# Five MLP up products placed in the last slots of the attention unit in front of it

## The chip, the cores and the metric

The kernel runs on one core of a Trainium2 chip. The metric is the device time of one execution in microseconds (us), the median of the runs shown. The engines are TensorE (PE in the profile, its weight loads PEld), VectorE (DVE), ScalarE (ACT), GpSimd (POOL) and SyncE (SP), which issues nearly all DMAs.

## What is computed

Two transformer layers with cross attention, in float32, on a batch of 4 sequences of 512 rows and width 512, with 16 heads of 32:

```python
# layer 0
x = x + out(attention(split(ln1(x) @ w_qkv + b_qkv), causal_or_given_mask)) 
x = x + out(attention(ln2(x) @ w_q + b_q, ctx @ w_kv + b_kv, mask))
x = x + gelu(ln3(x) @ w1 + b1) @ w2 + b2          # width 512 -> 2048 -> 512
# layer 1
x = x + out(attention(ln1(x) @ q_w, ctx @ k_w, ctx @ v_w, key_mask))
x = x + gelu(ln2(x) @ fc_w + fc_b) @ proj_w + proj_b
```

The attention is softmax(scores x scale, masked) @ v, per head. The float32 products are made of three matmuls each on rounded parts: high x high, high x low, low x high.

## The kernel before, in words

**Units.** The work is cut into 20 units of one batch element each: 0 to 3 self attention, 4 to 7 cross attention, 8 to 11 the first MLP, 12 to 15 attention over keys, 16 to 19 the second MLP (`KINDS`, L24). `ENDS` (L26) are units 7 and 15, the attention units with an MLP behind them.

**Slots.** An attention unit has 16 slots, one for each group of four heads and row tile of 128 (`QUADS`, L17). In a slot TensorE (`attention_slot`, L857) makes four score products, the values of the quad two slots back (L840), four item turns (the transposes of probabilities of the quad before, L802), each followed by a quarter of the slot's linear products (`linear`, L845), then every fourth slot the turn of the reciprocals (L810) and, where `tile_in` (L88) names one, the turn of a row tile (L794). VectorE masks the scores and takes row minima (L974, L996; L990 alone in units 12 to 15), ScalarE takes exponentials (L1162) and copies transposed items out of the bank (L1156). On every engine all instructions stand in one order written out by hand; semaphores join the engines.

**Linear products in slots.** `jobs_in` (L70) names them: slots 0 to 5 the unit's own q and k products, 6 to 9 the out products of the unit in front, 10 to 15 the first v, k and q products of the next. A product is 12 matmuls of 128x512: four steps of `three` (L697). In the units of `ENDS` slots 10 to 15 have none (L82). ScalarE copies a product out of the bank (`evict`, L1135) as the first thing of its next slot.

**Tiles.** The next unit's row tiles are loaded by SP, their statistics taken on VectorE (L932), normalised on POOL (`normalise_tile`, L584), turned on TensorE in slots 6 to 9, staged by ScalarE (L1131), rounded on POOL (`tile_high`, L594) and their low part taken on VectorE one slot later (`tile_low`, L936).

**Weights.** `w_hi` and `w_lo` have four slots of 512x512 in four pieces. A piece is fetched into one of four raw buffers, rounded by ScalarE (`weight_high`, L1180), and its low part taken by VectorE or POOL (`weight_low`). `weight_high` waits for the last job that used the slot (`slot_use`, L407). `SLOT_ORDER` (L30) is the order of the four; `highs_in` (L102) places the pieces of the next set in slots 2 to 5 and 6 to 13 of an ending unit: the first half of down (slot 2) first, then slots 1 and 0, the up weights. Slot 3 holds the out weights until the out products are done; then it takes the second half of down, with its low parts on POOL.

**Turn-over.** After an ending unit TensorE (`turn_over`, L872) makes values, then four item turns each followed by an up product (0 to 3) of the next unit, the turn of the reciprocals, the last values, up products 4 and 5, the four out products, up products 6 and 7; then `mlp_unit` (L894) starts with the first down product, which needs the second half of the down weights (L775) from its fifth step and each hidden part in turn (L776). On ScalarE (L1234) each item copy is followed by a gelu (`hidden`, L1188) out of the bank and a rounded copy (`hidden_high`, L1198); the rounding of slot 3 stands between the hidden parts 5 and 6. POOL's turn-over (L645) has the spread, the low parts of slot 3 and four additions of the bias; SP's (L520) four stores of the unit's output, each with a load of the next residual.

Of the kernel before, what the change touches and what calls it, by code (L numbers as in the profile page):

```python
# [8 lines left out]
KT = D // P  # L9
# [11 lines left out]
RAW = 4  # L21
# [72 lines left out]

# [7 lines left out]
def highs_in(u, s):  # L102

    own = set_of(u)
    if u in OPENS:
        return [(own, 3, s - 2)] if 2 <= s < 2 + KT else []
    if u == B:
        return [(own, 3, s - 14)] if s >= 14 else []
    if u == B + 1:
        return [(own, 3, s + 2)] if s < 2 else []  # L110
    if u == B - 1 or u in ENDS:
        n = own + 1
        if 2 <= s < 2 + KT:
            return [(n, 2, s - 2)]
        if 6 <= s < 14:
            return [(n, 1 - (s - 6) // KT, (s - 6) % KT)]
    return []


class Plan:  # L120


    def __init__(self):
# [36 lines left out]
        for chain in CHAINS:  # L160
# [35 lines left out]
        on_dve = on_pool = 0  # L196
        for i, order in enumerate(SLOT_ORDER):
# [27 lines left out]
def xattn_program(nc, ins, out):  # L225
# [53 lines left out]
    with ctx:  # L279
# [77 lines left out]
        ctx_hi = sem("ctx_hi")  # L357
        ctx_lo = sem("ctx_lo")
        h_hi = sem("h_hi")
        h_lo = sem("h_lo")  # L360
# [45 lines left out]

        def slot_use(i, slot):  # L407

            u = {1: B - 1, 2: 2 * B - 1, 7: 3 * B - 1, 8: 4 * B - 1}.get(i, 2 * B + i - 3 if i < 7 else 4 * B + i - 9)
            if attends(u):  # L410
                return [("q", u, 3), ("k", u, 3), ("v", u, 3), ("o", u, 3)][slot]
            if i == 7:
                return [("u", u, UP + 3), ("u", u, 2 * UP - 1), ("d", u, 2 * TT - 1), ("d", u, 2 * TT - 1)][slot]
            return [("u", u, 3), ("u", u, UP - 1), ("d", u, TT - 1), ("d", u, TT - 1)][slot]

# [29 lines left out]
        def _(sp):  # L445
# [124 lines left out]
        def _(pool):  # L570
# [6 lines left out]
            def weight_low(piece):  # L577
                _, slot, kt = piece
                n = piece_no[piece]
                pool.wait_ge(w_hi_done, n + 1)  # L580
                nc.gpsimd.tensor_tensor(w_lo[:, slot, kt, :], w_raw[:, n % RAW, :], w_hi[:, slot, kt, :].bitcast(f32),
                                        ALU.subtract).then_inc(w_lo_done["pool"], 1)
# [111 lines left out]
        def _(pe):  # L694
# [19 lines left out]
            def qk_part(key, kt):  # L714
# [3 lines left out]
                if kt == 0:  # L718
# [3 lines left out]
                c = slice(j * P, (j + 1) * P)  # L722
                end = three(bank(plan.bank_of[key]), (w_hi[:, which, kt, c], w_lo[:, which, kt, c]),
                            (yT_hi[buffer][:, kt, :], yT_lo[buffer][:, kt, :]), kt == 0, kt == KT - 1)
# [3 lines left out]
            def v_part(key, kt):  # L728
                _, u, t = key
                tiles, buffer = ("l", y_buffer(u)) if KINDS[u // B] == "self" else ("e", 1)  # L730
                if kt == 0:
                    bank_clear(key)
                    weights_ready(set_of(u), 2)
                    pe.wait_ge(x_lo, x_no[tiles, u, t] + 1)
                ts = slice(t * P, (t + 1) * P)
                end = three(bank(plan.bank_of[key]), (yT_hi[buffer][:, kt, ts], yT_lo[buffer][:, kt, ts]),
                            (w_hi[:, 2, kt, :], w_lo[:, 2, kt, :]), kt == 0, kt == KT - 1)
                if kt == KT - 1:
# [13 lines left out]

            def up_job(u, m):
                key = ("u", u, m)
                part, m = divmod(m, UP)
                bank_clear(key)
                if m % KT == 0:
                    weights_ready(set_of(u, part), m // KT)
                if part == 0 and m == 0:
                    pe.wait_ge(x_lo, x_no["l", u, TT - 1] + 1)  # L760
                buffer = y_buffer(u)
                c = slice((m % KT) * P, (m % KT + 1) * P)
                for kt in range(KT):
                    end = three(bank(plan.bank_of[key]), (w_hi[:, m // KT, kt, c], w_lo[:, m // KT, kt, c]),
                                (yT_hi[buffer][:, kt, :], yT_lo[buffer][:, kt, :]), kt == 0, kt == KT - 1)
                end.then_inc(a_done, 1)

            def down_job(u, part, t):
# [3 lines left out]
                for m in range(UP):  # L772
                    if t == 0:
                        if m % KT == 0:
                            weights_ready(set_of(u, part), 2 + m // KT)  # L775
                        pe.wait_ge(h_lo, UP * (2 * mlp_of(u) + part) + m + 1)  # L776
                    end = three(bank(plan.bank_of[key]), (hT_hi[:, m, ts], hT_lo[:, m, ts]),
                                (w_hi[:, 2 + m // KT, m % KT, :], w_lo[:, 2 + m // KT, m % KT, :]),
                                m == 0, m == UP - 1)
                end.then_inc(d_done, 1)  # L780
# [64 lines left out]
            def linear(u, s, quarter):  # L845

                jobs = jobs_in(u, s)
                for i in range(quarter * len(jobs), (quarter + 1) * len(jobs)):
# [3 lines left out]
                    elif key[0] == "v":  # L852
                        v_part(key, kt)
                    else:
                        qk_part(key, kt)
# [16 lines left out]
            def turn_over(u):  # L872
# [7 lines left out]
                for g in range(G):  # L880
                    item_turn(G * (end - 1) + g)
                    up_job(n, g)
                reciprocal_turn(NG * (body_of(u) + 1) - 1)
                values(end - 1)
                for m in (4, 5):
                    up_job(n, m)
                pe.wait_ge(norm_done, NG * (body_of(u) + 1))
                for t in range(TT):
                    for kt in range(KT):
                        out_part(("o", u, t), kt)  # L890
                for m in (6, 7):
                    up_job(n, m)

# [34 lines left out]
        def _(dve):  # L928
# [12 lines left out]
            def weight_low(piece):  # L941
                _, slot, kt = piece
                n = piece_no[piece]
                dve.wait_ge(w_hi_done, n + 1)
                nc.vector.tensor_tensor(w_lo[:, slot, kt, :], w_raw[:, n % RAW, :], w_hi[:, slot, kt, :].bitcast(f32),  # L945
                                        ALU.subtract).then_inc(w_lo_done["dve"], 1)
# [175 lines left out]
        def _(act):  # L1122
# [12 lines left out]
            def evict(key):  # L1135
                what, u, i = key
                act.wait_ge(a_done, a_no[key] + 1)
                body = body_of(u)
                src = bank(plan.bank_of[key])
                if what == "v":  # L1140
# [39 lines left out]
            def weight_high(piece):  # L1180
                i, slot, kt = piece
                n = piece_no[piece]
                if i and kt == 0:
                    wait_job(act, slot_use(i, slot))
                act.wait_ge(w_loaded[n % RAW], 16 * (n // RAW + 1))
                nc.scalar.activation(w_hi[:, slot, kt, :], w_raw[:, n % RAW, :], ACT.Copy).then_inc(w_hi_done, 1)  # L1186

            def hidden(u, m):  # L1188
# [3 lines left out]
                if n >= PROBS:  # L1192
                    act.wait_ge(h_lo, n - PROBS + 1)
                c = UP * half_of(u, m // UP) + m % UP
                nc.scalar.activation(h32[:, m % PROBS, :], bank(plan.bank_of[key]), ACT.Gelu_apprx_tanh,  # L1195
                                     bias=vec(hidden_bias[u // B], c)).then_inc(a_free, 1)

            def hidden_high(u, m):  # L1198
                act.wait_ge(a_free, a_no["u", u, m] + 1)
                if m == UP:  # L1200
# [150 lines left out]
```

## Time and profile before

| | |
|---|---|
| median of 3 runs | 2156.64 us (2156.00 to 2157.33) |
| the profiled execution, own time | 2156.41 us |
| its span, first to last instruction | 2154.6 us |
| TensorE busy | 97% of the span |
| ScalarE, VectorE, POOL busy | 70%, 59%, 25% |
| mean granted TensorE clock | 0.997 of full speed |

The trace is of one execution. Times in it count from the first instruction. A matmul's end is modelled, so starts are read rather than durations; "idle before" is the time in which an engine had nothing to run, with the engine that ended it. The first end (unit 7, slots 0 to 15) runs from 842.40 to the first up product at 955.37, the second (unit 15) from 1675.67 to 1783.16.

### The profile page before, as it was taken

How to read it: one execution, taken by the hardware profiler on the slowest of the kernel's cores; microseconds unless marked ns; L12 is line 12 of the kernel's file. 1: busy time of each engine (PE TensorE's matmuls, PEld its weight loads, DVE VectorE, ACT ScalarE, POOL GpSimd, SP SyncE). 2: the span in 40 equal slices, each digit the busy share in tenths (PEclk: the TensorE clock that was granted, in tenths of full speed). 3: DMA queues.
4: the chain of work that ended last, by engine and by line, in shares of the span. 5: the costliest groups of instructions: out<-in, count | busy, mean ns of one | idle time of the engine just before them, and what ended most of it. 6: DMA issues, size and time to landing. Idle time of an engine off the chain costs nothing.

```text
span 2154.6 us, 43550 instructions
## 1 busy us (share of the span) xinstructions
PE 2089.8 (97%) x16769; PEld 1594.5 (74%) x16769; DVE 1277.6 (59%) x2497; ACT 1498.9 (70%) x3364; POOL 539.4 (25%) x537
## 2 busy tenths in 40 slices
PE   4999999999999999979999999999999989999999
PEld 3667777767777777758888887677777767888887
DVE  4888888898888888962332325454646562323322
ACT  3888888898898889973442335898989894434422
POOL 3202121031323222206143253120203112351420
PEclk9999999999999999999999999999999999999999
DMA  5000102021111111123213134100102022232131
GB/s 172 12 2 9 53 6 85 16 84 45 60 60 50 50 50 60 41 64 118 98 59 118 37 112 162 37 26 21 61 16 76 11 90 89 69 103 98 59 96 42
DMA packets 73717, 135.53 MB, mean 63 GB/s; under 512 B 8252, under 2 KB 8872, under 8 KB 73512
## 3 DMA queue, kind: packets, MB, share of 16 engines
q1 hardware_dynamic: 71784, 129.59, 18.6%
q10 hardware_dynamic: 1728, 3.15, 0.5%
q8 instruction: 136, 2.23, 0.4%
q14 instruction: 69, 0.57, 0.1%
HBM read 111.73 MB, written 20.97 MB: 62 GB/s over the span
## 4 chain that ended last, share of the span: by engine, by line
PE 87%; DVE 6%; ACT 4%; issue 2%; POOL 0%; DMA 0%; ACTq 0%; SPq 0%; DVEq 0%; POOLq 0%
PE psum L698 18%; PE psum L699 18%; PE psum L700 18%; PE psum L802 14%; PE psum L825 8%; PE psum L840 7%; PE psum L794 2%; DVE probs L974 2%; DVE probs L996 2%; ACT probs L1162 1%; ACT pT L1156 1%; ACT xin L1131 1%; PE psum L810 1%; DVE w_lo L945 0%; DVE encT_lo L939 0%
## 5 line engine op out<-in xcount | busy, mean ns | idle before, releaser
L1162 ACT ACTIVATE probs<-probs,rowmin 128x512 f32<-128x512 f32 x768 | 550.6, 721 | 18.5 <-DVE rowmin L996 17.2
L1156 ACT ACTIVATE pT<-psum 128x512 f32<-128x512 f32 x768 | 450.4, 594 | 113.0 <-PE psum L802 108.8
L802 PE MATMUL psum<-ident,probs 128*128 128x128 f32 x3072 | 468.6, 277 | 13.9 <-ACT pT L1156 13.8
L802 PEld LDWEIGHTS psum<-ident,probs 128*128 128x128 f32 x3072 | 363.3, 141 | 133.2 <-issue 52.4
L974 DVE SCALAR_TENSOR_TENSOR probs<-psum,mask 128x2048 f32<-128x2048 f32 x128 | 293.2, 2290 | 130.4 <-PE psum L825 129.7
L996 DVE CUSTOM_DVE_ANT_0 probs<-probs,maskadd 128x512 f32<-128x512 f32 x512 | 342.9, 712 | 3.3
L1195 ACT ACTIVATE probs<-psum,vecs 128x512 f32<-128x512 f32 x128 | 89.0, 695 | 342.6 <-PE psum L700 342.6
L840 PEld LDWEIGHTS psum<-pT,v_sb 128*32 128x32 f32 x6144 | 157.2, 110 | 152.8 <-issue 84.1
L1023 DVE TENSOR_TENSOR hT_lo<-probs,hT_hi 128x512 fp32r<-128x512 f32 x128 | 92.9, 735 | 272.2 <-ACT hT_hi L1204 272.2
L990 DVE CUSTOM_DVE_ANT_0 probs<-psum,maskadd 128x512 f32<-128x512 f32 x256 | 164.1, 684 | 105.9 <-PE psum L825 105.3
L825 PE MATMUL psum<-k,q 32*128 32x512 f32 x1536 | 219.8, 642 | 5.3 <-ACT k L1148 3.1
L958 DVE TENSOR_TENSOR res<-psum,res 128x512 f32<-128x512 f32 x112 | 76.9, 687 | 248.9 <-PE psum L700 248.6
L840 PE MATMUL psum<-pT,v_sb 128*32 128x128 f32 x6144 | 209.0, 277 | 8.3 <-ACT pT L1156 8.1
L1186 ACT ACTIVATE w_hi<-w_raw 128x512 fp32r<-128x512 f32 x208 | 125.5, 629 | 107.6 <-DMA w_raw<-in_L_xattn_w 28.7
L605 POOL COPY rspread<-rinv 128x512 f32<-128x512 f32 x48 | 40.0, 834 | 638.7 <-DVE rinv L1005 617.4
L698 PE MATMUL psum<-w_hi,hT_hi 128*128 128x512 f32 x512 | 199.3, 389 | 0.0
L700 PE MATMUL psum<-w_hi,hT_lo 128*128 128x512 f32 x512 | 199.2, 389 | 0.0
L699 PE MATMUL psum<-w_lo,hT_hi 128*128 128x512 f32 x512 | 199.2, 389 | 0.0
L698 PE MATMUL psum<-encT_hi,w_hi 128*128 128x512 f32 x448 | 192.5, 430 | 6.1 <-DVE encT_lo L939 6.1
L698 PE MATMUL psum<-yT_hi,w_hi 128*128 128x512 f32 x448 | 193.6, 432 | 0.0
L699 PE MATMUL psum<-encT_lo,w_hi 128*128 128x512 f32 x448 | 176.3, 394 | 0.0
L700 PE MATMUL psum<-encT_hi,w_lo 128*128 128x512 f32 x448 | 176.3, 394 | 0.0
(79 smaller groups left out, 3541.5 us busy)
## 6 DMA issues: line engine op xcount, KB each, us to landing
w_raw<-in_L_xattn_w SPq DMA_DIRECT2D x80, 256.0 KB, 3.1
resid<-res SPq DMA_DIRECT2D x64, 256.0 KB, 2.0
xin<-resid SPq DMA_DIRECT2D x64, 256.0 KB, 4.8
res<-resid SPq DMA_DIRECT2D x64, 256.0 KB, 3.5
w_raw<-in_L_xattn_proj_w SPq DMA_DIRECT2D x40, 256.0 KB, 2.8
w_raw<-in_L_xattn_fc_w SPq DMA_DIRECT2D x40, 256.0 KB, 4.1
xin<-in_ctx SPq DMA_DIRECT2D x32, 256.0 KB, 4.9
xin<-in_x SPq DMA_DIRECT2D x16, 256.0 KB, 4.2
```

Of the source, the lines that this page charges most:

```text
L698: mm(dst, lhs[0], rhs[0], start=first, stop=False)
L699: mm(dst, lhs[0], rhs[1], start=False, stop=False)
L700: return mm(dst, lhs[1], rhs[0], start=False, stop=last)
L802: end = nc.tensor.transpose(dst[:, kt * P:(kt + 1) * P], probs[:, n % PROBS, kt * P:(kt + 1) * P], ident[:, :])
L825: mm(bank(SCORE + g), q32[h, j, qt * P:(qt + 1) * P], k32[h, j, :], start=True, stop=True)\
L840: end = mm(psum[HD * g:HD * (g + 1), AV, qt * P:(qt + 1) * P], v_sb[:, body % 2, kt, c:c + HD], pT[:, g, kt, :], start=kt == 0, stop=kt == ...
L974: nc.vector.scalar_tensor_tensor(out=probs[:, half:half + G, :], in0=psum[:, SCORE:SCORE + G, :], scalar=-SCALE, in1=mask[:, s % TT, :].un ...
L990: nc.vector.tensor_tensor_reduce(out=probs[:, n % PROBS, :], in0=bank(SCORE + g), in1=maskadd[:, u % 2, :], scale=-SCALE, scalar=3.0e38, o ...
L996: nc.vector.tensor_tensor_reduce(out=probs[:, n % PROBS, :], in0=probs[:, n % PROBS, :], in1=maskadd[:, s % TT, :], scale=1.0, scalar=3.0e ...
L1156: nc.scalar.activation(pT[:, n % G, :, :].rearrange("p k q -> p (k q)"), psum[:, TRANS + e % 2, :], ACT.Copy)\
L1162: nc.scalar.activation(probs[:, n % PROBS, :], probs[:, n % PROBS, :], ACT.Exp, bias=rowmin[:, c:c + 1], scale=-1.0, accum_out=rowsum[:, c ...
L1186: nc.scalar.activation(w_hi[:, slot, kt, :], w_raw[:, n % RAW, :], ACT.Copy).then_inc(w_hi_done, 1)
```

## The change

In an ending unit the up products 0 to 4 of the MLP unit behind it are made in slots 10 to 14, one in each. ScalarE copies each out of the bank into a buffer of the input tiles (`xin`) in its next slot, after a wait for the last row tile's low part; in the turn-over the gelu of these five reads that copy. For this the row tiles are turned in slots 5 to 8, and the order of the weights of the sets behind an ending unit is by role: the first half of the up weights in slots 2 to 5, the second in 6 to 9, the first half of down in 10 to 13. Each piece still goes to the place in `w_hi` that came free at that time (`HELD` says where each role lies). In the turn-over, halves of products 5 and 6 follow the four item turns, product 7 follows the last values, and the down product follows the out products at once. SP waits for five rounded hidden parts before it loads the tiles of the next MLP unit.

```diff
-SLOT_ORDER = [[2, 1, 0, 3] if i in (1, 2, 8) else [0, 1, 2, 3] for i in range(SETS)]
+ROLE_ORDER = [[2, 1, 0, 3] if i == 1 else [0, 1, 2, 3] for i in range(SETS)]
+HELD = [[0, 1, 2, 3]] * 2 + [[2, 1, 0, 3]] * 6 + [[0, 1, 2, 3]] * 5
+EARLY = 5
...
+    n = u + 1
     if u in ENDS:
-        return []
-    n = u + 1
+        return [("u", n, s - 10)] if s < 10 + EARLY else []
...
-    return ("l", n, s - 6) if 6 <= s < 10 else None
+    first = 5 if u in ENDS else 6
+    return ("l", n, s - first) if first <= s < first + TT else None
...
-        if 2 <= s < 2 + KT:
-            return [(n, 2, s - 2)]
-        if 6 <= s < 14:
-            return [(n, 1 - (s - 6) // KT, (s - 6) % KT)]
+        if 2 <= s < 2 + 3 * KT:
+            return [(n, ROLE_ORDER[n][(s - 2) // KT], (s - 2) % KT)]
...
-            ups(u + 1, 0, 6)
+            ups(u + 1, EARLY, UP)
             for t in range(TT):
                 job(("o", u, t), 7 - t % 2)
-            ups(u + 1, 6, UP)
...
+                if u - 1 in ENDS:
+                    sp.wait_ge(h_hi, 2 * UP * mlp_of(u) + EARLY)
                 if u + 1 < UNITS:
                     for t in range(TT):
                         load_tile(("l", u + 1, t))
...
+            def up_part(key, kt):
+                _, u, i = key
+                part, m = divmod(i, UP)
+                if kt == 0:
+                    bank_clear(key)
+                    if m % KT == 0:
+                        weights_ready(set_of(u, part), m // KT)
+                    if i == 0:
+                        pe.wait_ge(x_lo, x_no["l", u, TT - 1] + 1)
...
                 for g in range(G):
                     item_turn(G * (end - 1) + g)
-                    up_job(n, g)
+                    for kt in (0, 1) if g % 2 == 0 else (2, 3):
+                        up_part(("u", n, EARLY + g // 2), kt)
                 reciprocal_turn(NG * (body_of(u) + 1) - 1)
                 values(end - 1)
-                for m in (4, 5):
-                    up_job(n, m)
+                up_job(n, UP - 1)
                 pe.wait_ge(norm_done, NG * (body_of(u) + 1))
                 for t in range(TT):
                     for kt in range(KT):
                         out_part(("o", u, t), kt)
-                for m in (6, 7):
-                    up_job(n, m)
...
             def evict(key):
                 what, u, i = key
                 act.wait_ge(a_done, a_no[key] + 1)
+                src = bank(plan.bank_of[key])
+                if what == "u":
+                    act.wait_ge(x_lo, x_no["l", u, TT - 1] + 1)
+                    nc.scalar.activation(xin[:, i, :], src, ACT.Copy).then_inc(a_free, 1)
+                    return
...
             def hidden(u, m):
...
+                if early(u, m):
+                    act.wait_ge(a_free, a_no[key] + 1)
+                    nc.scalar.activation(h32[:, m % PROBS, :], xin[:, m, :], ACT.Gelu_apprx_tanh,
+                                         bias=vec(hidden_bias[u // B], c)).then_inc(early_done, 1)
+                    return
```

Left out are the places where `w_hi[:, slot]` became `w_hi[:, HELD[i][slot]]`, the renaming of `slot_use` to `replaced`, and `hidden_high`, which waits on `early_done` for the five.

## Rows read from the trace of the kernel before

**Rows 1.** The page: busy time of the engines, and the last chain by engine.

```profile
PE 2089.8 (97%) x16769; PEld 1594.5 (74%) x16769; DVE 1277.6 (59%) x2497; ACT 1498.9 (70%) x3364; POOL 539.4 (25%) x537
...
PE 87%; DVE 6%; ACT 4%; issue 2%; POOL 0%; DMA 0%; ACTq 0%; SPq 0%; DVEq 0%; POOLq 0%
```

**Rows 2.** Busy table: stretch, us; then PE, PEld, DVE, ACT, POOL busy, clock, DMA.

```profile
863.13:869.90 6.77, 6.77 (x70) 4.87 (x69) 6.08 (x13) 6.18 (x15) 0.00 (x0) 1.00 0.14 40
906.27:913.47 7.20, 7.20 (x74) 5.37 (x73) 6.67 (x12) 6.63 (x17) 0.61 (x1) 1.00 0.25 73
460.39:468.93 8.54, 7.53 (x73) 5.31 (x73) 8.47 (x17) 8.43 (x22) 3.46 (x4) 1.00 0.15 57
913.47:943.07 29.60, 21.92 (x285) 14.55 (x284) 29.46 (x53) 27.80 (x67) 1.59 (x2) 1.00 0.36 108
943.07:955.37 12.30, 8.60 (x94) 6.25 (x93) 9.05 (x21) 8.96 (x22) 0.61 (x1) 0.77 0.07 23
955.37:975.45 20.08, 20.08 (x122) 16.39 (x121) 4.72 (x7) 10.70 (x17) 0.00 (x0) 0.97 0.00 1
975.45:986.33 10.88, 10.88 (x49) 9.01 (x48) 2.77 (x4) 1.32 (x2) 0.00 (x0) 1.00 0.29 85
1746.38:1775.45 29.07, 22.21 (x285) 14.58 (x285) 20.44 (x54) 28.96 (x71) 1.23 (x2) 1.00 0.35 110
1775.45:1783.16 7.71, 5.72 (x93) 4.05 (x93) 3.73 (x11) 6.93 (x19) 0.00 (x0) 1.00 0.10 34
```

**Rows 3.** ScalarE's copies of v products out of the bank, all of them.

```profile
L1143 ACT ACTIVATE v_sb<-psum x48: 584/598/626, 46.1 to 1675.8; 128x512 f32<-128x512 f32 x48
```

**Rows 4.** VectorE's timeline, first end: start, us, instruction, idle before.

```profile
907.55 2.29 DVE L974 SCALAR_TENSOR_TENSOR probs<-psum,mask 128x2048 f32<-128x2048 f32 x1 [0.49 <-PE psum L825]
...
910.50 0.69 DVE L939 TENSOR_TENSOR yT_lo<-xin,yT_hi 128x512 fp32r<-128x512 f32 x1
...
946.44 2.28 DVE L974 SCALAR_TENSOR_TENSOR probs<-psum,mask 128x2048 f32<-128x2048 f32 x1
...
971.84 0.75 DVE L1016 SCALAR_TENSOR_TENSOR ctxT_lo<-ctx,vecs,ctxT_hi 128x512 fp32r<-128x512 f32 x1 [0.19 <-ACT ctxT_hi L1178]
```

**Rows 5.** TensorE's timeline, first end: waits of slot 15, first out, first down.

```profile
946.08 1.86 PE L840 MATMUL psum<-pT,v_sb 128*32 128x128 f32 x32 [1.87 <-ACT pT L1156]
...
952.86 1.81 PE L840 MATMUL psum<-pT,v_sb 128*32 128x128 f32 x32 [1.65 <-ACT pT L1156]
...
975.45 0.39 PE L698 MATMUL psum<-w_hi,ctxT_hi 128*128 128x512 f32 x1
...
991.77 0.39 PE L698 MATMUL psum<-w_hi,hT_hi 128*128 128x512 f32 x1
```

**Rows 6.** TensorE's timeline, second end: reciprocals, fifth up product, first out.

```profile
1795.60 0.60 PE L810 MATMUL psum<-ident,rspread 128*128 128x128 f32 x4
...
1797.14 0.50 PE L698 MATMUL psum<-yT_hi,w_hi 128*128 128x512 f32 x1
...
1802.73 0.39 PE L698 MATMUL psum<-w_hi,ctxT_hi 128*128 128x512 f32 x1
```

**Rows 7.** ScalarE's timeline: table switches, and what follows the out products.

```profile
956.37 1.28 ACT L1195 ACT_TABLE_LOAD   x1
...
958.93 0.69 ACT L1195 ACTIVATE probs<-psum,vecs 128x512 f32<-128x512 f32 x1 [1.28 <-PE psum L700]
...
986.53 2.20 ACT L1186 ACTIVATE w_hi<-w_raw 128x512 fp32r<-128x512 f32 x4 [9.52 <-PE psum L700]
...
992.69 0.63 ACT L1204 ACTIVATE hT_hi<-probs 128x512 fp32r<-128x512 f32 x1
...
1333.95 1.28 ACT L1162 ACT_TABLE_LOAD   x1
...
1336.01 0.73 ACT L1162 ACTIVATE probs<-probs,rowmin 128x512 f32<-128x512 f32 x1 [0.77 <-DVE rowmin L990]
```

**Rows 8.** POOL's timeline, first end: low parts of the second down weights.

```profile
987.25 5.50 POOL L581 TENSOR_TENSOR w_lo<-w_raw,w_hi 128x512 fp32r<-128x512 f32 x4 [32.08 <-ACT w_hi L1186]
```

More of the change, by code:

```diff
@@ L196, in __init__ @@
         on_dve = on_pool = 0
-        for i, order in enumerate(SLOT_ORDER):
+        for i, order in enumerate(ROLE_ORDER):
             for slot in order:
@@ L358, in xattn_program @@
         ctx_lo = sem("ctx_lo")
+        early_done = sem("early_done")
         h_hi = sem("h_hi")
@@ L405, in emptied, with replaced, early, held @@
             return ("k", u - 2, 3) if attends(u - 2) else ("u", u - 2, 2 * UP - 1)
-        def slot_use(i, slot):
+        def replaced(i, role):
             u = {1: B - 1, 2: 2 * B - 1, 7: 3 * B - 1, 8: 4 * B - 1}.get(i, 2 * B + i - 3 if i < 7 else 4 * B + i - 9)
+            role = HELD[i - 1].index(HELD[i][role])
             if attends(u):
-                return [("q", u, 3), ("k", u, 3), ("v", u, 3), ("o", u, 3)][slot]
+                return [("q", u, 3), ("k", u, 3), ("v", u, 3), ("o", u, 3)][role]
             if i == 7:
-                return [("u", u, UP + 3), ("u", u, 2 * UP - 1), ("d", u, 2 * TT - 1), ("d", u, 2 * TT - 1)][slot]
-            return [("u", u, 3), ("u", u, UP - 1), ("d", u, TT - 1), ("d", u, TT - 1)][slot]
+                return [("u", u, UP + 3), ("u", u, 2 * UP - 1), ("d", u, 2 * TT - 1), ("d", u, 2 * TT - 1)][role]
+            return [("u", u, 3), ("u", u, UP - 1), ("d", u, TT - 1), ("d", u, TT - 1)][role]
+        def early(u, m):
+            return u - 1 in ENDS and m < EARLY
+        def held(i, role):
+            return w_hi[:, HELD[i][role]], w_lo[:, HELD[i][role]]
         def wait_job(engine, key):
@@ L577, in weight_low @@
             def weight_low(piece):
-                _, slot, kt = piece
+                i, slot, kt = piece
                 n = piece_no[piece]
                 pool.wait_ge(w_hi_done, n + 1)
-                nc.gpsimd.tensor_tensor(w_lo[:, slot, kt, :], w_raw[:, n % RAW, :], w_hi[:, slot, kt, :].bitcast(f32),
+                nc.gpsimd.tensor_tensor(w_lo[:, HELD[i][slot], kt, :], w_raw[:, n % RAW, :], w_hi[:, HELD[i][slot], kt, :].bitcast(f32),
                                         ALU.subtract).then_inc(w_lo_done["pool"], 1)
@@ L722, in qk_part @@
                 c = slice(j * P, (j + 1) * P)
-                end = three(bank(plan.bank_of[key]), (w_hi[:, which, kt, c], w_lo[:, which, kt, c]),
+                high, low = held(set_of(u), which)
+                end = three(bank(plan.bank_of[key]), (high[:, kt, c], low[:, kt, c]),
                             (yT_hi[buffer][:, kt, :], yT_lo[buffer][:, kt, :]), kt == 0, kt == KT - 1)
@@ L735, in v_part @@
                 ts = slice(t * P, (t + 1) * P)
+                high, low = held(set_of(u), 2)
                 end = three(bank(plan.bank_of[key]), (yT_hi[buffer][:, kt, ts], yT_lo[buffer][:, kt, ts]),
-                            (w_hi[:, 2, kt, :], w_lo[:, 2, kt, :]), kt == 0, kt == KT - 1)
+                            (high[:, kt, :], low[:, kt, :]), kt == 0, kt == KT - 1)
                 if kt == KT - 1:
@@ L751, in out_part, with up_job @@
                     end.then_inc(d_done, 1)
[L753 to L760, printed above, removed]
+            def up_part(key, kt):
[7 more added lines that the diff above has]
+                        pe.wait_ge(x_lo, x_no["l", u, TT - 1] + 1)
                 buffer = y_buffer(u)
                 c = slice((m % KT) * P, (m % KT + 1) * P)
+                high, low = held(set_of(u, part), m // KT)
+                end = three(bank(plan.bank_of[key]), (high[:, kt, c], low[:, kt, c]),
+                            (yT_hi[buffer][:, kt, :], yT_lo[buffer][:, kt, :]), kt == 0, kt == KT - 1)
+                if kt == KT - 1:
+                    end.then_inc(a_done, 1)
+            def up_job(u, m):
                 for kt in range(KT):
-                    end = three(bank(plan.bank_of[key]), (w_hi[:, m // KT, kt, c], w_lo[:, m // KT, kt, c]),
-                                (yT_hi[buffer][:, kt, :], yT_lo[buffer][:, kt, :]), kt == 0, kt == KT - 1)
-                end.then_inc(a_done, 1)
+                    up_part(("u", u, m), kt)
             def down_job(u, part, t):
@@ L776, in down_job @@
                         pe.wait_ge(h_lo, UP * (2 * mlp_of(u) + part) + m + 1)
+                    high, low = held(set_of(u, part), 2 + m // KT)
                     end = three(bank(plan.bank_of[key]), (hT_hi[:, m, ts], hT_lo[:, m, ts]),
-                                (w_hi[:, 2 + m // KT, m % KT, :], w_lo[:, 2 + m // KT, m % KT, :]),
-                                m == 0, m == UP - 1)
+                                (high[:, m % KT, :], low[:, m % KT, :]), m == 0, m == UP - 1)
                 end.then_inc(d_done, 1)
@@ L853, in linear @@
                         v_part(key, kt)
+                    elif key[0] == "u":
+                        up_part(key, kt)
                     else:
@@ L941, in weight_low @@
             def weight_low(piece):
-                _, slot, kt = piece
+                i, slot, kt = piece
                 n = piece_no[piece]
                 dve.wait_ge(w_hi_done, n + 1)
-                nc.vector.tensor_tensor(w_lo[:, slot, kt, :], w_raw[:, n % RAW, :], w_hi[:, slot, kt, :].bitcast(f32),
+                nc.vector.tensor_tensor(w_lo[:, HELD[i][slot], kt, :], w_raw[:, n % RAW, :], w_hi[:, HELD[i][slot], kt, :].bitcast(f32),
                                         ALU.subtract).then_inc(w_lo_done["dve"], 1)
@@ L1137, in evict @@
                 act.wait_ge(a_done, a_no[key] + 1)
+                src = bank(plan.bank_of[key])
[3 more added lines that the diff above has]
+                    return
                 body = body_of(u)
-                src = bank(plan.bank_of[key])
                 if what == "v":
@@ L1183, in weight_high @@
                 if i and kt == 0:
-                    wait_job(act, slot_use(i, slot))
+                    wait_job(act, replaced(i, slot))
                 act.wait_ge(w_loaded[n % RAW], 16 * (n // RAW + 1))
-                nc.scalar.activation(w_hi[:, slot, kt, :], w_raw[:, n % RAW, :], ACT.Copy).then_inc(w_hi_done, 1)
+                nc.scalar.activation(w_hi[:, HELD[i][slot], kt, :], w_raw[:, n % RAW, :], ACT.Copy).then_inc(w_hi_done, 1)
             def hidden(u, m):
@@ L1198, in hidden_high @@
             def hidden_high(u, m):
-                act.wait_ge(a_free, a_no["u", u, m] + 1)
+                if early(u, m):
+                    act.wait_ge(early_done, EARLY * (u // B // 4) + m + 1)
+                else:
+                    act.wait_ge(a_free, a_no["u", u, m] + 1)
                 if m == UP:
```

## The prediction

> **What bounds the kernel now.** The first part of the page and its chain of waits come first: TensorE is busy 97% of the span and 87% of the last chain is its own work [rows 1]. So time comes out only where TensorE stands idle, or runs at its lower clock, and the question is where that is. The table by stretch answers it [rows 2]. One slot of an attention unit that carries a linear product takes 6.77 us and is full of TensorE work; with four more transposes (a row tile, or the reciprocals) it takes 7.20. The ends of units 7 and 15 are different. Their slots 10 to 14 carry no product: 29.60 us with TensorE busy 21.92 and VectorE 29.46, and 29.07 us with TensorE 22.21 and ScalarE 28.96. There VectorE (first end) and ScalarE (second) set the pace. Slot 15 and the turn-over up to the first up product add 12.30 us (TensorE 8.60, granted clock 0.77) and 7.71 us (5.72, clock 1.00). Behind that TensorE is full: eight up products and four out products.
>
> **The slots: a product under them.** A product is 12 matmuls; four in a row take 10.88 us, 2.72 each [rows 2]. Five go into slots 10 to 14. Four such slots at 6.77 and one, slot 12, at 7.20 make 34.28 us, if TensorE sets the pace. Does it? VectorE has 29.46 us of work there less one low part of a tile, which moves to slot 9; ScalarE has 28.96, less the staging of the last tile, plus five copies out of the bank at 0.60 [rows 2, 3], 31.96 at most. Both are under 34.28. The slots grow by 34.28 - 29.60 = 4.68 us and by 34.28 - 29.07 = 5.21 us.
>
> **Slot 15.** In the second end it runs as before, 7.71. In the first, VectorE is late today: the masking of slot 15's scores starts at 946.44, 3.37 us behind the slot's start at 943.07. With VectorE on time it starts 1.28 behind (907.55 for the slot that began at 906.27) [rows 2, 4]. That gives 2.09 back. So the first up product of the turn-over starts 4.68 - 2.09 = 2.59 us and 5.21 us later than before.
>
> **The turn-over.** Before: from the first up product to the point at which the first down product needs the second half of its weights (four of its eight steps, 2.72 us): 20.08 + (991.77 - 975.45 = 16.32) + 2.72 = 39.12 us and (1802.73 - 1783.16 = 19.57) + 16.32 + 2.72 = 38.61 us [rows 2, 5, 6]. After: three up products 8.16; the three item turns between them, 12.44 - 4 x 2.72 = 1.56; reciprocals and values, 1.54; what the two products behind them took over 5.44, 0.15 [rows 6]. Sum 11.41, then four out products 10.88: 22.29. The out products wait for the last context: its low part ended at 972.59 [rows 4], 2.86 ahead of 975.45; with one product (2.72) less in front, 0.14 is left, so I take no wait, and 0 to 1 us as bounds.
>
> **What is late next.** Up products 6 and 7 stood behind the out products and hid a chain. The down half's second weights go where the out weights lie, so ScalarE's rounded copies start 0.20 us after the last out product (986.53 against 986.33); POOL's first low part starts 0.72 later, and the four take 5.50: 6.42 us [rows 2, 7, 8]. Four steps of down cover 2.72 of it now, against 8.16 before. TensorE waits 3.70 us. ScalarE's gelu of products 6 and 7 now also stands behind those copies: 2.20, then two pairs of 0.69 and 0.63, and the low parts, some 6 us after the out products, needed 1.4 us behind the wait: covered. From the first up product: 22.29 + 6.42 = 28.71 us, 10.41 and 9.90 less than before.
>
> Net: 10.41 - 2.59 = 7.82 and 9.90 - 5.21 = 4.69, 12.5 us. Against this stands the clock. In the first end the granted clock is 0.77 in slot 15 and 0.97 behind it [rows 2], which cost 12.30 x 0.23 = 2.8 and 20.08 x 0.03 = 0.6 us, 1.7 for each of the two waits of 1.87 and 1.65 us [rows 5]. The sum of after has the second end's full-clock 11.41, so if the first end's slot 15 falls again, as the same slot does now, 0.5 goes off: 12.0. If it doesn't, 1.1 more comes out of slot 15 and nothing is lost: 13.6. And the new wait of 3.70 us is followed by dense work, twice. Bounds: 0 (the second end's slot 15 idles 2 us with the clock at 1.00) and 1.7 each. The new wait is longer than any of these, so I take 1.7 each, 3.4. **Forecast: 12.0 - 3.4 = 8.6 us off.** The profiled execution is 2156.41 us by its own time (span 2154.6), the median of the runs 2156.64, so the two stand alike: 2147.8.
>
> **Edits that I cost at nothing.** Tiles turned in slots 5 to 8 instead of 6 to 9: 0.43 moves from slot 9 to slot 5, and VectorE's and POOL's parts with it. The last tile's low part in slot 9 ends near 911.2 [rows 4]; the first up step comes over 2 us into slot 10 (913.47), 4 us of cover; without it each us late is a us. On POOL normalising now stands ahead of the spread in slot 4 and no longer in slot 8; the reciprocals turn at the slot's end. The statistics run in slot 3, and SP still issues the loads in slots 1 to 4, ahead of the engines; if a load were late, VectorE and the scores behind it would wait. The new order of the first weights fills the same places in the same slots: no copy more. The held copies in the input tiles block the next unit's four loads and the weight fetches queued behind them on SP until the fifth rounded gelu; but SP's four stores stand ahead, and they wait for the out products, later than that. The gelu reads the copy instead of the bank: the same count. ScalarE's copy of a product waits for TensorE at the start of a slot, with the exponentials behind it and TensorE's item turns behind those; units 0 to 6 do this with their v products at 6.77 where no tile is staged.
>
> **A table load comes onto the path.** ScalarE's change from exp to gelu takes 1.28 us, started right after the copy ahead of it, and is hidden by the first up product [rows 7]. Now it sits between the first and the second item copy, and TensorE needs the second copy some 1.5 us later than the load lets it come, so I cost it at nothing. The gaps behind a load are 1.28 us (put down to TensorE) and 0.77 (put down to VectorE). The Trainium skill (ScalarE: Activation LUTs, What ACT_TABLE_LOAD costs) adds a drain of about 1380 ns to a load of 1283, 2.66 us a switch; by that the sum would be about 1.4 us per end worse. The second gap is shorter than this drain, so here the trace speaks against it.
>
> **The rivals.**
> - *The clock holds.* No low stretch in either place: 2156.4 - 13.6 = 2142.8. For it: 1.00 over the second end. Against: the first end.
> - *ScalarE sets the pace of the slots.* In unit 3 a slot with a copied product, a context part, a weight copy and a staged tile took 8.54, ScalarE 8.43 of it [rows 2]. Less 0.43 for the tile that is 1.34 over 6.77. Slots 11 to 13 of both ends at that: 6 x 1.34 = 8.0, 2155.8, no change. Against: the staging, four instructions, is gone there, and ScalarE's sum leaves 2.3 us.
> - *The table switch costs its gap.* The whole 1.28 behind the load comes onto the path in both ends: 2150.4. This is the case in which the skill's drain would hold.
> - *The change does not do what it says.* Up product 0 waits for tile or weights in slot 10 and the slots stretch until the 8.6 is gone: 2156.4.
> - *Slower: the clock stays low behind the new wait.* The place is the first down products. If all four ran low, work of 8 x 2.72 = 21.8 us would take 43.5 in each end: 2 x (21.8 - 1.7) = 40 us, 2188. It decides from 6 us lost per end (12.0 / 2), 12 us at the low level. Against: each low stretch in the first end ended within its 12.30 us. The Trainium skill (TensorE: Matmul & The Clock Gate, What's actually happening) has the low level as the default that sustained activity releases; by that, dense down products would end it soon.
>
> **How the numbers follow.** Forecast 0.45, clock holds 0.24, ScalarE's pace 0.10, table 0.08, no effect 0.04, slower by the clock 0.05, unseen 0.04. About 0.2%, 4.3 us, is what a measurement of this kernel can tell from no change. Faster: 0.45 + 0.24 + 0.08, a third of ScalarE's case and half of the unseen, 0.82; same 0.11; slower 0.07. The range: 2142.0, a little under the clock's case, to 2153.5, which takes in the table and most of ScalarE's; what is left out is the ends.
>
> **What would show it.** Slots 10 to 14 of both ends at 6.77 and 7.20 with TensorE full; out products 22.3 - 10.9 = 11.4 us behind the first up product, with no wait; a wait of 3.7 us on POOL's low part in the first down product, and clock 0.5 for some us behind it. The forecast is wrong if the slots are over 7 us, if the down wait is missing or twice as long, or if the out products wait for the context.

## The result, and the profile after

The changed kernel takes 2147.45 us (median of 6 runs, 2145.45 to 2150.80), the kernel before 2156.32 in its runs beside it: ratio 0.9964, 95% interval 0.9954 to 0.9974. The profiled execution took 2148.26 us, its span is 2146.5 against 2154.6.

The busy table of the changed kernel, columns as in [rows 2]. The first eight stretches are the first end's slots 10 to 14, slot 15, first up product to first out product, the out products, the first four steps of down with the wait, the next six steps, what follows them, and slot 6 of unit 7; then four of the second end: slots 10 to 14, slot 15, the first four down steps with the wait, the next six.

```profile
913.85:948.12 34.27, 34.27 (x346) 24.82 (x345) 32.43 (x61) 31.82 (x75) 0.97 (x1) 1.00 0.30 94
948.12:956.42 8.30, 5.71 (x93) 4.04 (x93) 6.11 (x14) 7.08 (x18) 0.00 (x0) 1.00 0.03 9
956.42:967.76 11.34, 11.34 (x87) 9.25 (x86) 4.34 (x7) 10.27 (x17) 0.61 (x1) 1.00 0.08 18
967.76:978.67 10.91, 10.91 (x50) 9.02 (x48) 3.46 (x5) 1.36 (x3) 0.00 (x0) 1.00 0.31 84
978.67:985.05 6.38, 2.88 (x13) 2.07 (x11) 3.41 (x3) 4.61 (x8) 5.46 (x5) 0.91 0.46 150
985.05:991.91 6.86, 6.86 (x18) 5.42 (x19) 1.79 (x4) 0.00 (x0) 5.33 (x4) 0.58 0.96 307
991.91:998.77 6.86, 6.86 (x32) 5.68 (x31) 1.65 (x4) 3.45 (x6) 5.73 (x5) 1.00 0.42 136
...
884.36:891.93 7.57, 7.39 (x74) 5.29 (x73) 7.18 (x15) 7.35 (x18) 3.46 (x4) 1.00 0.02 3
...
1740.06:1774.32 34.26, 34.26 (x345) 24.81 (x344) 20.63 (x53) 31.45 (x73) 0.62 (x1) 1.00 0.29 94
1774.32:1782.03 7.71, 5.72 (x94) 4.04 (x93) 3.18 (x10) 6.97 (x18) 0.00 (x0) 1.00 0.11 36
...
1804.27:1810.66 6.39, 2.88 (x14) 2.07 (x12) 3.42 (x3) 4.60 (x8) 5.48 (x5) 0.95 0.47 152
1810.66:1817.73 7.07, 7.07 (x19) 5.54 (x19) 1.96 (x4) 0.53 (x1) 5.33 (x4) 0.57 0.96 311
```

Against [rows 2]: slots 10 to 14 are full of TensorE work now, and the turn-over is short. What is new stands behind the out products of each end: a stretch with TensorE busy 2.88 of 6.38 us, then six steps that take 6.86 and 7.07 us at a granted clock of 0.58 and 0.57. At full clock six steps are 6 x 0.68 = 4.08 (a product of four steps takes 2.72). TensorE's timeline of the changed kernel, columns as in [rows 5], names the waits:

```profile
955.00 1.08 PE L860 MATMUL psum<-pT,v_sb 128*32 128x128 f32 x32 [2.25 <-ACT pT L1180]
...
985.05 0.80 PE L710 MATMUL psum<-w_hi,hT_hi 128*128 128x512 f32 x1 [3.50 <-POOL w_lo L593]
...
1810.66 0.79 PE L710 MATMUL psum<-w_hi,hT_hi 128*128 128x512 f32 x1 [3.51 <-POOL w_lo L593]
```

The fifth step of the first down product waits 3.50 us for POOL's low parts and its first matmul then takes 0.80 us; with the clock at 1.00 it takes 0.50 behind a wait (experiments 1 to 3) and 0.39 in a dense row. ScalarE's and POOL's timelines of the first end, to be read beside [rows 7, 8]:

```profile
956.70 0.60 ACT L1180 ACTIVATE pT<-psum 128x512 f32<-128x512 f32 x1 [0.35 <-PE psum L822]
957.32 1.28 ACT L1221 ACT_TABLE_LOAD   x1
958.61 0.72 ACT L1221 ACTIVATE probs<-xin,vecs 128x512 f32<-128x512 f32 x1
...
978.87 2.20 ACT L1210 ACTIVATE w_hi<-w_raw 128x512 fp32r<-128x512 f32 x4 [9.71 <-PE psum L712]
```

```profile
979.59 5.41 POOL L593 TENSOR_TENSOR w_lo<-w_raw,w_hi 128x512 fp32r<-128x512 f32 x4 [22.27 <-ACT w_hi L1210]
```

The chain behind the last out product is 0.20 + 0.72 + 5.41, the one of before, only uncovered. In slot 15 of the first end, the masking of its scores and ScalarE's first exponential behind it, and that exponential in the kernel before:

```profile
949.40 2.29 DVE L994 SCALAR_TENSOR_TENSOR probs<-psum,mask 128x2048 f32<-128x2048 f32 x1 [0.64 <-PE psum L845]
...
952.46 0.72 ACT L1186 ACTIVATE probs<-probs,rowmin 128x512 f32<-128x512 f32 x1 [0.48 <-DVE rowmin L1016]
...
950.33 0.71 ACT L1162 ACTIVATE probs<-probs,rowmin 128x512 f32<-128x512 f32 x1
```

The balance by stretch, from these rows and [rows 2, 5, 6]; for slots 4 to 9 the starts of slots 4 and 10 in TensorE's timelines are taken:

| us against before | first end | second end |
|---|---|---|
| slots 4 to 9 (43.89 - 43.57, 43.57 - 43.21) | +0.32 | +0.36 |
| slots 10 to 14 (34.27 - 29.60, 34.26 - 29.07) | +4.67 | +5.19 |
| slot 15 (8.30 - 12.30, 7.71 - 7.71) | -4.00 | 0 |
| first up product to the fifth down step (28.63 - 39.12, 28.63 - 38.61) | -10.49 | -9.98 |
| low clock behind the wait (6.86 - 4.08, 7.07 - 4.08) | +2.78 | +2.99 |
| sum | -6.72 | -1.44 |

Together -8.2, and the span fell by 8.1. So nothing is left over that the rest of the edit (SP's wait, the new order of the weights) could have cost.

### The profile page after: what moved, and what is told of

Its sections match the earlier page's. It is cut to its first block, busy times and chain, and to the rows that moved or that the text cites. A ratio compares the mean times of both kernels' runs of the same rounds, so it can differ in the third digit from the quotient of the medians.

```text
span 2146.5 us, 43575 instructions
## 1 busy us (share of the span) xinstructions
PE 2090.1 (97%) x16769; PEld 1593.6 (74%) x16769; DVE 1281.5 (60%) x2497; ACT 1504.0 (70%) x3374; POOL 538.7 (25%) x537
## 4 chain that ended last, share of the span: by engine, by line
PE 89%; DVE 4%; ACT 4%; issue 2%; POOL 1%; DMA 0%; ACTq 0%; SPq 0%; DVEq 0%
PE psum L710 18%; PE psum L711 18%; PE psum L712 18%; PE psum L822 15%; PE psum L845 9%; PE psum L860 8%; PE psum L814 2%; DVE probs L994 1%; DVE probs L1016 1%; ACT xin L1151 1%; ACT probs L1186 1%; ACT pT L1180 1%; PE psum L830 1%; POOL w_lo L593 1%; DVE encT_lo L959 0%
## 5 line engine op out<-in xcount | busy, mean ns | idle before, releaser
L1224 ACT ACTIVATE probs<-psum,vecs 128x512 f32<-128x512 f32 x118 | 82.0, 695 | 324.9 <-PE psum L712 324.9
```

## The experiments

Each kernel was timed beside the kernel before on the same chip (2155.65, 2155.94 and 2155.36 us in the three sets). The changed kernel had its own set beside it (2156.32), so kernels of different sets are best compared by their ratios to it.

**1. The low parts of the second down weights on VectorE.**

```diff
-LOW_ON_DVE = [...]
+LOW_ON_DVE = [...] + [(2, 3), (8, 3)]
...
# VectorE's turn-over, behind the four out residuals; gone from POOL's
+                for piece in slot_pieces(set_of(n), 3):
+                    weight_low(piece)
```

> The changed kernel with the four low parts of the second down weights, in both turn-overs, on VectorE instead of POOL. Theory A (the 3.5 us wait in the first down product is POOL's 5.4 us of low parts, and the wait brings the low clock behind it, 2.8 and 3.0 us): the low parts are then done 3.4 us after the out products, the wait is 0.7 us, the clock stays at 1.00, and the time falls by 2 x 2.8 + 5.8 = 11.4 to 2136 us. Theory B (the wait is POOL's, the low clock is not its consequence): 2 x 2.8 = 5.6 less, 2141.8. Theory C (gelu 6 and 7 behind ScalarE's rounded copies are what the down product really waits for): a wait of the same length on the hidden parts, 2147.

2138.53 us, ratio 0.9923 (0.9909 to 0.9936). TensorE's and VectorE's timeline:

```profile
984.20 0.50 PE L708 MATMUL psum<-w_hi,hT_hi 128*128 128x512 f32 x1 [1.64 <-DVE w_lo L963]
```

```profile
980.54 3.60 DVE L963 TENSOR_TENSOR w_lo<-w_raw,w_hi 128x512 fp32r<-128x512 f32 x4
```

The busy table, from the fifth down step on (six steps' time), and from slot 15's last wait to the first out product:

```profile
984.20:988.28 4.08, 4.08 (x17) 3.07 (x18) 2.96 (x3) 0.35 (x1) 1.73 (x2) 1.00 0.59 182
954.41:968.80 14.39, 14.39 (x121) 11.69 (x121) 4.37 (x7) 12.08 (x21) 0.61 (x1) 0.88 0.07 19
```

The wait fell from 3.50 to 1.64 and the clock behind it is 1.00, in both ends. That is theory A; B would have kept the low clock and its 5.8 us, C the wait. The size missed by 2.5 us. The wait is 0.9 longer per end than forecast, because the four low parts took 3.60 us. And in this execution the clock was low for a while behind slot 15's wait of 2.25 us, where it had held in the profiled execution of the changed kernel: 14.39 us from that wait to the first out product against 967.76 - 955.00 = 12.76, 1.6 more.

**2. The wait filled with matmuls that nobody reads.**

```diff
+                        if u - 1 in ENDS and part == 0 and m == KT:
+                            for _ in range(14):
+                                mm(bank(TRANS), hT_hi[:, 0, ts], hT_hi[:, 0, :], start=True, stop=True)
                         if m % KT == 0:
                             weights_ready(set_of(u, part), 2 + m // KT)
```

> The changed kernel with 14 more matmuls of 128x512 (3.2 us, into a bank that nobody reads) in the place of the wait, in both turn-overs; the low parts stay on POOL. Theory A (idleness brings the low clock): fifth step of the first down product at the same time as before, clock 1.00 behind it, 2.8 + 3.0 = 5.8 us less than the changed kernel, 2141.7. Theory B (the low clock comes from something else, for instance the start of the down products): no gain, 2147.5, or 0.5 more.

2144.13 us, ratio 0.9945 (0.9931 to 0.9958). The busy table: the stretch from the first down step to the fifth, and the next six steps, in each end.

```profile
980.01:986.47 6.46, 6.05 (x27) 4.69 (x25) 3.49 (x3) 4.62 (x8) 5.55 (x5) 1.00 0.48 150
986.47:990.55 4.08, 4.08 (x18) 3.35 (x19) 1.48 (x3) 0.00 (x0) 4.08 (x3) 1.00 0.92 307
1803.86:1810.33 6.47, 6.06 (x27) 4.69 (x26) 3.49 (x3) 4.62 (x8) 5.55 (x5) 1.00 0.45 146
1810.33:1814.41 4.08, 4.08 (x18) 3.35 (x19) 1.48 (x3) 0.00 (x0) 4.08 (x3) 1.00 0.91 271
```

The fifth step comes as late as before (6.46 us against 6.38), and the six steps behind it take 4.08 instead of 6.86 and 7.07, at 1.00. So it is TensorE's idleness that brings the low clock here, and the low clock alone cost 5.8 us in the profile of the changed kernel. The median fell by 3.3 only, 2.4 short of the forecast. In this execution too the clock was low behind slot 15, and the way from there to the first out product was 1.6 us longer for it; the rest was not traced.

**3. Up product 7 behind the out products.**

```diff
                 values(end - 1)
-                up_job(n, UP - 1)
                 pe.wait_ge(norm_done, NG * (body_of(u) + 1))
...
                         out_part(("o", u, t), kt)
+                up_job(n, UP - 1)
```

The bank of the product is planned in the same order.

> The changed kernel with up product 7 behind the out products instead of ahead of them. Theory A (one product in front of the out products just covers the context chain, and products behind them cover POOL's low parts): the out products wait 2.6 us for the last context, the down product 0.8 us for the low parts, together what they were; a wait of 2.25 us in slot 15 did not lower the clock, so the clock holds and 5.8 us go: 2141.5. If 2.6 us of waiting lowers the clock as well: 2147. Rival (the context chain has more slack than one product): no wait ahead of the out products, 2136.

2144.78 us, ratio 0.9957 (0.9945 to 0.9970). TensorE's timeline:

```profile
969.25 0.47 PE L711 MATMUL psum<-w_hi,ctxT_hi 128*128 128x512 f32 x1 [2.59 <-DVE ctxT_lo L1037]
...
988.31 0.50 PE L711 MATMUL psum<-w_hi,hT_hi 128*128 128x512 f32 x1 [0.85 <-POOL w_lo L594]
```

The waits came as worked out, 2.59 and 0.85 (the same in the second end). A product can cover one chain or the other; the waiting is 3.4 us either way. In the second end the clock held behind both waits. In the first it was low for a while behind slot 15 and again behind the first out product (0.70 over the 5.75 us from 969.25), but not behind the 0.85. The median lies between the two forecasts, and its difference to the changed kernel, 2.7 us, is inside the spread of the runs, so the time decides little here; the rows do.

**4. Only the tiles a slot sooner, in the kernel before.**

```diff
-    return ("l", n, s - 6) if 6 <= s < 10 else None
+    first = 5 if u in ENDS else 6
+    return ("l", n, s - first) if first <= s < first + TT else None
```

> The kernel before with its row tiles turned in slots 5 to 8 in the two ending units, and nothing else changed. In the changed kernel slot 6 takes 7.56 us instead of 7.20 and slots 4 to 9 take 43.57 instead of 43.21. Theory A (ScalarE stages the tile at the end of slot 5 and copies the last q product out directly behind it, so slot 6 starts late): slot 6 is 7.56 here too, and slots 10 to 14 keep their 29 to 30 us; 0.7 us more in all, under what the measurement can tell. Rival (the slots' 0.36 comes from the early up products or the weights' order): slot 6 is 7.20.

2153.08 us, one run, inside the spread of the kernel before (2151.68 to 2157.34), so only the rows say something. The busy table: slot 6 of unit 7, and slots 10 to 14 of both ends.

```profile
881.46:889.03 7.57, 7.39 (x73) 5.29 (x72) 7.18 (x15) 7.35 (x18) 3.46 (x4) 1.00 0.02 3
910.96:940.37 29.41, 21.93 (x286) 14.56 (x285) 29.27 (x52) 27.06 (x65) 0.97 (x1) 1.00 0.36 109
1744.33:1772.14 27.81, 22.23 (x285) 14.57 (x284) 20.08 (x53) 27.72 (x68) 0.61 (x1) 1.00 0.34 115
```

Slot 6 takes 7.57 with the tiles alone, 7.20 in the kernel before, so the 0.3 to 0.4 us per end is theirs. That slots 10 to 14 would not change was wrong for the second end: 27.81 instead of 29.07, as the last staging (1.50 on ScalarE) has left them and ScalarE, busy 28.96 of the 29.07, set their pace. In the changed kernel TensorE sets it, and this gain is not seen. That slot 6 is long because ScalarE stages a tile and copies a q product one behind the other is read from the order, not shown.

**5. Three of the four bias additions on POOL held back until the low parts are done** (experiment 1 and this).

```diff
                 for t in range(TT):
+                    if t == 1:
+                        wait_low(pool, (set_of(n), 3, KT - 1))
                     bias_res(n, t)
```

> The kernel with the low parts on VectorE, and POOL's second bias addition held back until the four low parts are done. There the wait was 1.64 us, not the 0.7 forecast, and the four low parts took 3.60 us. Theory A (POOL's bias addition of 1.36 us ran beside them and held VectorE up; both engines can't have their operands at once): the four take 2.5 us, the wait is 0.7 us, 1.9 us less in all, 2136.6. Theory B (the low parts are paced by ScalarE's rounded copies, or slow in themselves): they take 3.6 again and nothing changes, 2138.5.

2141.01 us, ratio 0.9935 (0.9923 to 0.9948). VectorE's (with one row of POOL's) and TensorE's timeline:

```profile
978.25 2.50 DVE L965 TENSOR_TENSOR w_lo<-w_raw,w_hi 128x512 fp32r<-128x512 f32 x4
981.04 1.61 DVE L1043 TENSOR_TENSOR hT_lo<-probs,hT_hi 128x512 fp32r<-128x512 f32 x1 [0.30 <-ACT hT_hi L1238]
...
980.83 2.97 POOL L624 TENSOR_TENSOR res<-res,obias 128x512 f32<-128x512 f32 x2 [4.53 <-DVE w_lo L965]
```

```profile
980.80 0.50 PE L710 MATMUL psum<-w_hi,hT_hi 128*128 128x512 f32 x1 [0.54 <-DVE w_lo L965]
982.71 0.50 PE L710 MATMUL psum<-w_hi,hT_hi 128*128 128x512 f32 x1 [0.24 <-DVE hT_lo L1043]
984.40 0.50 PE L710 MATMUL psum<-w_hi,hT_hi 128*128 128x512 f32 x1 [0.71 <-DVE hT_lo L1043]
```

The four took 2.50 instead of 3.60 and the wait is 0.54: the cause is the one named. The gain forecast, 1.9 us, is not there: the bias additions now meet the low parts of hidden parts 6 and 7 (1.61 us for one whose median over the kernel before is 0.69), and TensorE waits 0.24 and 0.71 for those. 1.49 us of waiting instead of 1.64: the stall moved one step on. The median is even above experiment 1's, within the spread of both.

**6. Each early product copied out of the bank twice.**

```diff
-                    nc.scalar.activation(xin[:, i, :], src, ACT.Copy).then_inc(a_free, 1)
+                    nc.scalar.activation(xin[:, i, :], src, ACT.Copy)
+                    nc.scalar.activation(xin[:, 5, :], src, ACT.Copy).then_inc(a_free, 1)
```

> The changed kernel with each of the ten early copies out of the bank made twice (the second into an input buffer that nobody reads). Theory A (TensorE sets the pace of slots 10 to 14 and ScalarE has over 2 us to spare in 34): slots 10 to 14 stay at 34.3 us in both ends, the time at 2147.5. Rival (ScalarE is at the edge and sets the pace as soon as a little is added): 10 x 0.5 = 5 us more, 2152.5.

2147.66 us, the time of the changed kernel. Slots 10 to 14 of both ends in the busy table:

```profile
912.71:947.30 34.59, 34.46 (x346) 24.75 (x345) 32.44 (x61) 33.32 (x79) 0.98 (x1) 1.00 0.27 93
1741.36:1775.63 34.27, 34.27 (x345) 24.77 (x344) 20.63 (x53) 32.81 (x77) 0.62 (x1) 1.00 0.29 94
```

ScalarE's work grew by 1.5 and 1.4 us, the slots by 0.32 and 0.01. TensorE sets their pace; in the first end most of ScalarE's spare time is used up with the second copy, as TensorE now waits a little (34.46 busy of 34.59).

**7. A sixth early product, in slot 15** (on experiment 5), with ScalarE's and VectorE's order in the turn-over changed so that item copies and context chain come ahead of the gelus.

```diff
-EARLY = 5
+EARLY = 6
...
-                    for kt in (0, 1) if g % 2 == 0 else (2, 3):
-                        up_part(("u", n, EARLY + g // 2), kt)
+                    for kt in ((), (0, 1), (), (2, 3))[g]:
+                        up_part(("u", n, EARLY), kt)
...
# ScalarE
+                evict(("u", n, EARLY - 1))
                 for g in range(G):
                     copy_item(G * (end - 1) + g)
-                    hidden(n, g)
-                    if g:
-                        hidden_high(n, g - 1)
                 copy_reciprocals(group)
-                hidden_high(n, 3)
+                hidden(n, 0)
                 context_high(group)
-                for m in (4, 5):
+                hidden_high(n, 0)
+                for m in (1, 2, 3, 4, 5):
```

> The last kernel but one (low parts on VectorE, bias held back) with a sixth up product made early, in slot 15, halves of product 6 behind the second and fourth item turn, and ScalarE's gelus moved behind all four item copies so that the context chain comes first. Slot 15 and the turn-over up to the first out product take 19.64 us in the first end and 19.07 in the second of the changed kernel, with TensorE idle for 2.6 and 2.0 us of it. Theory A (this idle time can take a product like slots 10 to 14): 16.8 us, 2.8 and 2.3 less, 2131.5. Rival (slot 15 idles because the item copies of two quads and the exponentials stand in a chain on ScalarE, and the sixth copy comes on top): the idle time stays elsewhere, at most 1 us less, 2136.

2133.24 us, ratio 0.9898 (0.9883 to 0.9913). The busy table, from slot 15 to the first out product, both ends:

```profile
948.23:965.56 17.33, 16.99 (x177) 13.02 (x177) 7.93 (x17) 13.77 (x29) 0.61 (x1) 1.00 0.05 16
1767.30:1784.63 17.33, 16.99 (x177) 13.02 (x177) 4.98 (x13) 13.77 (x29) 0.61 (x1) 1.00 0.06 17
```

17.33 instead of 19.64 and 19.07: 4.1 us less against 5.1 forecast. TensorE idles for 0.34 us of it, and the clock stayed at 1.00. The median fell by 7.8 from experiment 5; beside the 4.1 us, the low clock behind slot 15 of that execution (1.6 us) is gone, and less waiting is left in the first down products.

**8. The order alone** (experiment 5 with the order of 7 and five early products).

> The kernel with low parts on VectorE and the bias held back, five early products as in the change, and only the new order of ScalarE's and VectorE's work in the turn-over (all item copies and the context chain first, gelus behind). Theory A (with six early products it was the sixth product that filled TensorE's idle time; with five, products cover the context chain in either order): slot 15 and the turn-over up to the first out product stay at 19.6 and 19.1 us when the clock holds, and the time stays with that of five early products, 2139 to 2141. Rival (the order brought the gain): 17.3 us, 2135.

2140.48 us, ratio 0.9929 (0.9916 to 0.9943). The same stretch in the second end, with the clock at 1.00:

```profile
1770.21:1789.69 19.48, 17.24 (x178) 13.14 (x177) 4.98 (x13) 13.52 (x28) 0.61 (x1) 1.00 0.04 15
```

19.48 us, 0.4 more than the 19.07 of the changed kernel: with five products the order brings nothing, and with the same order the sixth product takes 19.48 to 17.33. So the gain of 7 is not the order's alone. What the sixth product would bring in the old order wasn't tried.

**9. Gelu 6 and 7 ahead of the rounding of the second down weights** (on 7; VectorE's low parts, not printed here, follow the same order).

```diff
+                for m in (6, 7):
+                    hidden(n, m)
+                    hidden_high(n, m)
                 for piece in slot_pieces(set_of(n), 3):
                     weight_high(piece)
-                for m in (6, 7):
-                    hidden(n, m)
-                    hidden_high(n, m)
```

> The kernel with six early products, and gelu and rounding of hidden parts 6 and 7 ahead of ScalarE's rounding of the second down weights (and their low parts ahead of those of the weights). With six early products the first down product waited 0.54 us for the weights' low parts and 0.26 for hidden part 6. Theory A (only the weights' chain is left): the 0.26 goes, the wait of 0.54 stays, 0.5 us in all, below what can be measured, 2132.7. Rival (the four low parts are slower beside POOL or the wait grows): 2134 or more.

2132.17 us, ratio 0.9894 (0.9880 to 0.9907). Only one wait is left in the first down product, 0.54 us; the 0.26 for hidden part 6 is gone, less than can be timed. It has the lowest median here, 15 us under the changed kernel, but its interval overlaps with that of 7.

## Why the prediction was right, term by term

The forecast was 2147.8, the result 2147.45; of the profiled executions' 8.1 us less span, 8.6 had been forecast. The places of the gain and of the new wait were right. Three terms were not, and that the total came so close is luck: against the forecast, slot 15 and the clock around it brought 2.4 us more (1.9, and the 0.5 taken off for the turn-over), the low clock behind the new wait took 2.4 more, and the tiles took 0.7 that stood at nothing; the turn-overs were 0.2 shorter than forecast.

- **Slots:** 34.28 forecast, 34.27 and 34.26 measured, TensorE busy all through. That it sets the pace is also what experiment 6 shows.
- **Slot 15, first end: mis-sized.** 10.2 us forecast, 8.30 measured. The masking starts 1.28 us behind the slot's start, as forecast. The low clock did not come back in this execution: from the slot's last wait to the first up product it is 956.42 - 955.00 = 1.42 us, 955.37 - 952.86 = 2.51 before, so 1.1 of the 1.9, as the prediction had it for that case. The other 0.8 lies between the masking and that wait, where ScalarE's exponentials had stood behind late item copies: the first starts 952.46 - 949.40 = 3.06 us behind the masking, 950.33 - 946.44 = 3.89 before. In the profiled executions of experiments 1, 2, 3, 5, 6 and 8 the clock did fall behind the same 2.25 us wait: it varies from run to run. What decides it was not found.
- **Turn-over:** 28.71 us from the first up product to the fifth down step, 28.63 measured in both ends. No wait ahead of the out products: the 0.14 us of slack held. Experiment 3 took one product more from in front of them and they waited 2.59, which puts the slack at 2.72 - 2.59 = 0.13.
- **The new wait:** 3.70 forecast, 3.50 and 3.51 measured, on POOL's low parts as named. Gelu 6 and 7 were covered, as forecast; experiment 5 is where that cover ends.
- **The clock behind it: mis-sized.** 1.7 us per end forecast, 2.78 and 2.99 measured. The price came from the two low stretches of the first end [rows 2, 5], which followed shorter waits; the bound of 1.7 was too low. (The second of them did not end within the slot's 12.30 us, as the prediction says, but ran on into the turn-over, whose clock is 0.97.) That the idle time is the cause is shown by experiments 1 and 2. The rival that the clock stays low did not come: behind the six steps it is 1.00. The Trainium skill (TensorE: Matmul & The Clock Gate, What's actually happening) has sustained activity release the clock; the trace agrees.
- **Tiles a slot sooner: costed at nothing.** They took 0.3 to 0.4 us per end (experiment 4).
- **The table load:** the load started 0.02 us after the copy ahead of it (956.70 + 0.60, 957.32), the gelu 0.01 us after the load's end (957.32 + 1.28, 958.61), and TensorE is busy without a gap from the first up product to the first out product. So the rival of the table switch falls. The drain of about 1380 ns in the Trainium skill (ScalarE: Activation LUTs, What ACT_TABLE_LOAD costs) is not seen at this switch.

Where the gain went: ten products of 2.72 us left the turn-overs, 27 us. 9.9 came back as longer slots, 7.0 as the new wait, 5.8 as its low clock, 0.7 in slots 4 to 9; slot 15 of the first end gave 4.0.

## What to carry to other kernels

Work moved under a stretch that another engine bounds is worth its length less what the stretch grows by, and the place it leaves must be read as closely as the place it goes to: two products behind the out products were the cover of a chain that no row of before showed as a wait. When a wait of some us is followed by dense matmuls, price the wait and the low clock that may come behind it; here the second was 80% of the first. The chain uncovered in this way was cheaper to shorten (four low parts on VectorE, idle at the time, 8.9 us) than to cover again with a product that another chain needed (experiment 3).

## What the runs showed of the hardware

- The clock: a wait of 3.5 us in the first down product was followed by the lower level (1.2 GHz, granted clock 0.5) in both ends each time it stood (changed kernel, experiment 6), one of 2.25 us in the first end's slot 15 in six of the seven profiled executions that had it. A wait of 1.65 us in the second end's slot 15 was never followed by it, in nine executions; in the first end of the kernel before, waits of 1.87 and 1.65 us both were. The 2.59 us of experiment 3 was in the first end, and not in the second. So the length of the last wait alone does not tell.
- VectorE beside POOL: four low parts with two operands in SBUF took 3.60 us with a POOL addition of 1.36 us beside them, 2.50 alone (experiments 1 and 5), and one of the hidden low parts 1.61 beside POOL's additions against 0.69. The Trainium skill (SBUF — State Buffer, Who interferes with whom) has a VectorE instruction with two SBUF inputs contend with a GpSimd instruction that reads SBUF, one blocking the other; the rows agree, as VectorE lost 1.10 and 0.92 us there.
